# Two images' recurrences overlapped across a step, x streamed, and a maximum spread by a matmul with ones

**Profile.** How to read it: one execution, slowest core, us unless ns; L and a number is a source line. 1 busy time by engine, 2 the same in 40 slices (tenths; PEclk the granted TensorE clock), 3 DMA queues, 4 the chain that set the end, 5 groups by cost and what they waited for, 6 DMA issues and landing times.

```text
span 2082.9 us, 28640 instructions
## 1 busy us (share of the span) xinstructions
PE 1611.3 (77%) x9844; PEld 1085.4 (52%) x9844; DVE 1540.5 (74%) x2752; ACT 1103.9 (53%) x1906; POOL 43.4 (2%) x53
## 2 busy tenths in 40 slices
PE   0898877898779977888778987798778987796054
PEld 0885674457634675456744676346754567342011
DVE  5224698957977599856979579875898579774976
ACT  1312646646555556546555566554565565553564
POOL 4000000000000000000000000000000000000000
PEclk9999989999889989899989999899888998898556
DMA  3112000120001100220001200111002200010000
GB/s 81 40 33 60 24 26 11 49 57 9 24 24 40 54 9 24 59 58 8 24 11 49 59 9 24 27 50 41 9 24 59 57 9 9 14 31 15 0 0 30
DMA packets 35391, 64.72 MB, mean 31 GB/s; under 512 B 11040, under 2 KB 17984, under 8 KB 33600
## 3 DMA queue, kind: packets, MB, share of 16 engines
q1 hardware_dynamic: 35232, 62.71, 11.0%
HBM read 14.17 MB, written 12.58 MB: 13 GB/s over the span
## 4 chain that ended last, share of the span: by engine, by line
PE 35%; issue 27%; DVE 22%; ACT 13%; SPq 1%; DMA 1%; DVEq 0%; POOL 0%; ACTq 0%; POOLq 0%
PE bank L461 20%; PE bank L453 5%; ACT bx L770 3%; ACT ax L771 3%; PE bank L503 3%; DVE q_run L1091 2%; DVE ex L1098 2%; DVE p_run L1102 2%; ACT bx L774 2%; DVE bx L1094 2%; DVE v_acc L923 2%; ACT ax L775 2%; PE bank L574 1%; DVE p_run L1107 1%; DVE q_run L1096 1%
## 5 line engine op out<-in xcount | busy, mean ns | idle before, releaser
L461 PE MATMUL bank<-wq_a,x_a 128*128 128x192 f16 (+1 forms) x2376 | 453.7, 259 | 36.8 <-DVE cols L1202 30.0
L461 PE MATMUL bank<-wq_b,x_b 128*128 128x192 f16 (+1 forms) x2376 | 453.0, 259 | 0.0
L677 ACT ACTIVATE qkT<-bank,pix_mask 128x192 f32<-128x192 f32 (+1 forms) x264 | 105.9, 414 | 341.6 <-PE bank L461 341.6
L461 PEld LDWEIGHTS bank<-wq_a,x_a 128*128 128x128 f16 (+1 forms) x2376 | 248.7, 105 | 50.5 <-DVE cols L1202 30.1
L503 PE MATMUL bank<-qkT 128*96 128x192 f32 x528 | 143.6, 355 | 145.0 <-ACT qkT L677 145.0
L461 PEld LDWEIGHTS bank<-wq_b,x_b 128*128 128x128 f16 (+1 forms) x2376 | 247.5, 104 | 11.7 <-issue 9.3
L461 PE MATMUL bank<-v_a,a_a 128*96 128x512 f16 x576 | 225.8, 392 | 0.0
L461 PE MATMUL bank<-v_b,a_b 128*96 128x512 f16 x576 | 224.0, 389 | 0.0
L565 PE MATMUL bank<-hbuf,par 96*96 96x512 f32 x128 | 90.0, 842 | 161.5 <-DVE hbuf L1049 101.0
L1091 DVE TENSOR_TENSOR_SCAN q_run<-ax,q_run,bx 96x512 f32<-96x512 f32 x128 | 158.8, 1270 | 19.7 <-ACT ax L775 19.0
L1123 DVE TENSOR_TENSOR_SCAN o_run<-cols,o_run,kv 96x512 f32<-96x512 f32 x128 | 157.2, 1268 | 0.0
(11 more groups left out here) (161 smaller groups left out, 2998.7 us busy)
## 6 DMA issues: line engine op xcount, KB each, us to landing
x_b<-x_a SPq DMA_DIRECT2D x32, 195.0 KB, 2.5
x_c<-low SPq DMA_DIRECT2D x96, 65.0 KB, 2.0
xs<-x SPq DMA_DIRECT2D x8, 768.0 KB, 5.3
xs<-x SPq DMA_DIRECT2D x16, 384.0 KB, 4.5
out<-xs SPq DMA_DIRECT2D x8, 768.0 KB, 4.3
out<-xs SPq DMA_DIRECT2D x16, 384.0 KB, 4.0
v_b<-v_a SPq DMA_DIRECT2D x16, 195.0 KB, 2.5
v_c<-low SPq DMA_DIRECT2D x48, 65.0 KB, 2.0
```

The lines of the kernel that those rows point to most:

```text
L461: mm = pe.matmul(dst, stationary, moving, start=(i == 0), stop=(i == n - 1))
L677: act.activation(qkT[0:m, i % QRING, :], QBANK[RING.index(("q", i)) % 3][0:m, 0:QK], ACT.Copy, scale=pix_mask[0:m, i:i + 1]).then_inc(qk_e ...
```

**Starting point.**

| | us |
|---|---|
| median of 3 runs | 2087.6 |
| lowest, highest | 2083.7, 2087.61 |
| the profiled execution, its own time | 2085.18 |
| its span in the profile | 2082.9 |

**Reference program.**

```python
def reference(x, ...):                      # x: [8, 96, 64, 64]
    x = x + L0(_gn(x), ...)                 # conv attention block
    x = x + L1(_gn(x), ...)                 # bidirectional WKV block
    return x

# L0 (the part that reaches the output)
qkv = dwconv3x3(conv1x1(x, w_qkv), w_qkv_dw)
q, k, v = split(qkv); q, k = l2norm(q), l2norm(k)        # over the 4096 pixels
attn = softmax(einsum('bhds,bhes->bhde', q, k) * temperature)
out  = conv1x1(einsum('bhde,bhes->bhds', attn, v), w_proj)
vf   = dwconv3x3(conv1x1(out, w_kv), w_kv_dw)[second half]
outf = conv1x1(einsum('bhde,bhes->bhds', attn, vf), w_projf)

# L1
k, v, r = xs @ Wk.T, xs @ Wv.T, xs @ Wr.T                # xs: [b, 4096, 96]
x_bi = 0.5 * (wkv_scan(k, v) + flip(wkv_scan(flip(k), flip(v))))
h = layernorm_over_channels(sigmoid(r) * x_bi) * ln_g + ln_b
out = h @ Wo.T
# wkv_scan, one step per pixel: a running maximum o, and sums p, q scaled by it
no = max(o, u + k);  y = (e^(o-no) p + e^(u+k-no) v) / (e^(o-no) q + e^(u+k-no))
no2 = max(w + o, k); p = e^(w+o-no2) p + e^(k-no2) v;  q = e^(w+o-no2) q + e^(k-no2)
```

**Patch.**

- The pairs of the recurrence begin at slots 8, 16, 23, 30, 37, 45, 52 and 60, so that an image's recurrence runs over into the next step (a step has 60 slots). A step then holds three images: L0 of t, L1 of t-1, and the end of L1 of t-2. The last step has L1 of image 7 with the end of L1 of image 6.
- The second group norm is spread over slots 0 to 5; the scaled weights of r are made apart, at slot 20. Each pair's k and v are projected just ahead of it, over two banks in turn where it was four; k and v of two images share one ring in `kv`.
- x of the next image comes in pairs of chunks through a small ring (`xst`), once for the statistics and once for the split; x is loaded a third time whole, into `xs`, for the sums. Statistics, split and puts are spread over slots 10 to 58.
- The depthwise taps of v go in four parts, one a slot, and the sums of p stand one slot behind those of q.
- The largest entry of the attention matrices is spread over the partitions by a matmul of ones with a diagonal matrix and a maximum on VectorE, in place of GpSimd's all-reduce.
- The loop runs over two images a turn.

```diff
-UNIT_SLOT = [2, 3, 15, 16]
-TAP_SLOT = [8, 21]
-BESIDE = dict(pairs=[4, 8, 15, 20, 25, 30, 36, 41], max=0, exp=3, scan=6, den=7, y=8, r=8, gate=9,
+PERIOD = SLOTS + 1
+UNIT_SLOT = [7, 8, 19, 20]
+TAP_SLOT = [11, 25]
+TAP_PARTS = 4
+BESIDE = dict(pairs=[8, 16, 23, 30, 37, 45, 52, 60], max=0, exp=3, scan=6, sums=7, den=7, y=8, r=8, gate=9,
               centre=10, square=11, var=12, rstd=13, norm=13, wo=14, last=15)
-ALONE = dict(pairs=[4, 9, 14, 19, 24, 30, 37, 44], max=0, exp=3, scan=6, den=7, y=8, r=8, gate=9,
+ALONE = dict(pairs=[8, 16, 21, 26, 31, 37, 44, 51], max=0, exp=3, scan=6, sums=7, den=7, y=8, r=8, gate=9,
              centre=10, square=11, var=12, rstd=13, norm=13, wo=14, last=15)
...
-STATS_OUT, STATS_MID = 43, 50
-MEAN_SLOT, VAR_SLOT = 51, 52
-SPLIT_SLOT = 53
+GN2 = dict(stats=0, mean=1, spread=2, var=2, scale=3, bias=4, copied=5, r=20)
+STREAM = 2
+STATS_SLOT = [10, 17, 27, 33]
+LOAD_SLOT = [2, 4, 12, 19, 29, 35, 49, 52]
+KEEP_SLOT = 22
+MEAN_SLOT, VAR_SLOT = 44, 45
+SPLIT_SLOT = [47, 48, 50, 51, 53, 54, 56, 57]
...
@@ project_kv (TensorE)
                 if n == 0:
-                    pe.wait_ge(kvr_ready, b + 1)
-                if n == 3:
-                    pe.wait_ge(bias_sb, b + 1)
-                if n >= 4:
-                    pe.wait_ge(kv_evac, 2 * NCH * b + n - 3)
-                pe.matmul(bank[4 + n % 4][0:C, :], kvr_scaled[:, which * C:(which + 1) * C], xslot(b, chunk),
+                    pe.wait_ge(kvr_ready, 2 * b + 1)
+                if n < 2 and before(b):
+                    pe.wait_ge(ln_var, NCH * b - 3 + n)
+                if n >= 2:
+                    pe.wait_ge(kv_evac, 2 * NCH * b + n - 1)
+                if n in (4, 5) and before(b):
+                    pe.wait_ge(ln_var, NCH * b - 5 + n)
+                pe.matmul(bank[4 + n % 2][0:C, :], kvr_scaled[:, which * C:(which + 1) * C], xslot(b, chunk),
                           start=True, stop=True).then_inc(kv_proj, 1)
...
@@ step (TensorE)
-                        if KV_SLOT <= slot < KV_SLOT + NCH // 2:
-                            for n in range(4):
-                                project_kv(b1, 4 * (slot - KV_SLOT) + n)
+                        for n in range(2 * NCH):
+                            if slot == times["pairs"][n // 4] - 2 + n % 4 // 2:
+                                project_kv(b1, n)
+                    if b2 is not None:
+                        recurrence(b2, slot + PERIOD, BESIDE, b1)
+                    if b1 is not None:
                         recurrence(b1, slot, times)
...
@@ largest (TensorE; VectorE; GpSimd)
+                if slot == ATT["largest"]:
+                    pe.wait_ge(amax_ready, b + 1)
+                    pe.matmul(AMAX[0:C, :], ones[0:C, 0:C], rk_diag[:], start=True, stop=True).then_inc(amax_all, 1)
...
+                    dve.tensor_scalar(rk_diag[:], ident, att[:, 9:10], None, ALU.mult).then_inc(amax_ready, 1)
                     dve.wait_ge(amax_all, b + 1)
+                    dve.tensor_reduce(att[:, 10:11], AMAX[0:C, :], AX, ALU.max).then_inc(amax_sb, 1)
...
-                if slot == ATT["largest"]:
-                    pool.wait_ge(amax_ready, b + 1)
-
-                    pool.tensor_tensor(pool_junk[:], minus_half, minus_half, ALU.mult)
-                    pool.partition_all_reduce(att[:, 10:11], att[:, 9:10], C, RMAX).then_inc(amax_all, 1)
...
@@ the loop (every engine)
-            step(0, None, 1)
-            step(1, 0, 2)
-            with pe.Fori(2, B - 1) as t:
-                step(t, t - 1, t + 1)
-            step(B - 1, B - 2, None)
-            step(None, B - 1, None)
+            step(FIRST[0], None, None, FIRST[1])
+            step(FIRST[1], FIRST[0], None, FIRST[2])
+            with pe.Fori(2, B - 2, 2) as t:
+                for k in range(2):
+                    step(Image(t + k, k), Image(t + k - 1, 1 - k), Image(t + k - 2, k), Image(t + k + 1, 1 - k))
+            step(FIRST[B - 2], FIRST[B - 3], FIRST[B - 4], FIRST[B - 1])
+            step(FIRST[B - 1], FIRST[B - 2], FIRST[B - 3], None)
+            step(None, FIRST[B - 1], FIRST[B - 2], None)
```

More of the change, by code:

```diff
@@ L107, with ring, __init__, __add__ @@
 ATT = dict(norms=34, logits=35, softmax=36, factors=37, taps=37, matrices=38, largest=39, split=40)
-LOAD_OUT, LOAD_MID = BESIDE["pairs"][HALF], store_slots(BESIDE)[0] + 1
-STATS_OUT, STATS_MID = 43, 50
-MEAN_SLOT, VAR_SLOT = 51, 52
-SPLIT_SLOT = 53
-ORDER = [c for j in range(HALF) for c in (j, NCH - 1 - j)]
+GN2 = dict(stats=0, mean=1, spread=2, var=2, scale=3, bias=4, copied=5, r=20)
[5 more added lines that the diff above has]
+SPLIT_SLOT = [47, 48, 50, 51, 53, 54, 56, 57]
+ORDER = [c for j in range(HALF) for c in (j, NCH - 1 - j)]
+def ring():
+    items = [item for i in range(NQ) for item in
+             [("q", i)] + [("g", 0)] * (i == 1) + [("v", u) for u in range(UNITS) if UNIT_SLOT[u] == i]]
+    where, before_it, last, free = {}, {}, {}, [0, 1, 2]
+    for item in items:
+        if item == ("g", 0):
+            bank = 2
+        else:
+            busy = last.get(2) == ("g", 0) and item[0] == "q" and item[1] <= GN2["copied"]
+            bank = min((k for k in range(3) if not (busy and k == 2)), key=lambda k: items.index(last[k]) if k in last else -1)
+        before_it[item], last[bank], where[item] = last.get(bank), item, bank
+    return where, before_it
+RING_BANK, RING_BEFORE = ring()
+class Image:
+    def __init__(self, n, parity):
+        self.n, self.parity = n, parity
+    def __add__(self, k):
+        return self.n + k
+    def __sub__(self, k):
+        return self.n - k
+    def __mul__(self, k):
+        return self.n * k
+    __radd__, __rmul__ = __add__, __mul__
 def at(slot, times, event, first=0):
@@ L251, in xslot, with xin, st_value, kplane @@
         def xslot(b, chunk, n=1):
[L253 to L258, removed]
+            o = (b.parity * NCH + chunk) * CHUNK
+            return xs[:, o:o + n * CHUNK]
+        def xin(b, chunk):
+            if not before(b):
+                return xslot(b, chunk)
+            o = chunk % (2 * STREAM) * CHUNK
+            return xst[:, o:o + CHUNK]
+        def st_value(b, n):
+            return 16 * (NCH // STREAM * (b - 1) + n // 2 + 1)
         def chunk_of(j, d):
             return j if d == 0 else NCH - 1 - j
-        def kslice(which, chunk, d):
-            v = kv[:, which, chunk * CHUNK:(chunk + 1) * CHUNK]
+        def kplane(b, which, chunk):
+            o = (chunk + HALF * b.parity) % NCH * CHUNK
+            return kv[:, which, o:o + CHUNK]
+        def kslice(b, which, chunk, d):
+            v = kplane(b, which, chunk)
             return v[:, ::-1] if d else v
@@ L324, in build @@
         SETUP_DVE = 17
+        FIRST = [Image(n, n % 2) for n in range(B)]
         block = ctx.enter_context(nc.Block())
@@ L391, in block1, with step @@
                 if slot == store_slots(times)[1]:
-                    sp.wait_ge(fin, lnu(b + 1, HALF, 0))
+                    sp.wait_ge(fin, NCH * (b + 1))
+                    store(b, 2)
                     store(b, 1)
[L394 to L403, removed]
+            def step(b0, b1, b2, bn):
                 times = BESIDE if b0 is not None else ALONE
@@ L407, in step @@
                         block0(b0, slot)
+                        if slot == KEEP_SLOT and before(b0):
+                            load_kept(b0, b2)
+                    if b2 is not None:
+                        block1(b2, slot + PERIOD, BESIDE)
                     if b1 is not None:
@@ L463, in accumulate, with bank_free, v_unit @@
                     mm.then_inc(done, 1)
[L465 to L476, removed]
+            def bank_free(b, item, b1):
+                older = RING_BEFORE[item]
+                if older == ("g", 0):
+                    if b1 is not None:
+                        pe.wait_ge(bias_sb, b1 + 1)
+                elif older is None:
+                    if before(b):
+                        pe.wait_ge(x1_ready, NCH * b)
+                elif older[0] == "q":
+                    pe.wait_ge(qk_evac, NQ * b + older[1] + 1)
+                else:
+                    pe.wait_ge(v_evac, UNITS * b + older[1] + 1)
+            def v_unit(b, u, b1):
                 r0, r1 = band_rows(u)
@@ L784, in step @@
                     if b1 is not None:
-                        if KV_SLOT <= slot < KV_SLOT + NCH // 2:
-                            for n in range(4):
-                                evacuate_kv(b1, 4 * (slot - KV_SLOT) + n)
+                        for n in range(2 * NCH):
+                            if slot == times["pairs"][n // 4] - 1 + n % 4 // 2:
+                                evacuate_kv(b1, n)
+                    if b2 is not None:
+                        recurrence(b2, slot + PERIOD, BESIDE)
+                    if b1 is not None:
                         recurrence(b1, slot, times)
@@ L795, in _ @@
             for i in range(NCH):
-                split_x(0, i)
+                split_x(FIRST[0], i)
```

(49 more changed lines are left out.)

222 lines of the change are left out of this document (137 added, 85 removed).

**Effect.** The kernel now needs 2.7% more time.

The change made the kernel slower: 2140.86 us (median of 4 runs, 2139.93 to 2146.11) against 2085.65 us for the kernel before, run beside it. The ratio is 1.0271, 95% interval 1.0255 to 1.0286. The profiled execution's span is 2144.0 us, against 2082.9 us.

The account below looks back on a forecast made before the run. The bound was the step running one image's conv block beside the previous image's recurrence, with gaps from uneven stages. Seven steps give 105 us, the tail costs 25: 2087.6 - 105 + 25 = 2008 us, range 1930 to 2080 us.

Parts of the forecast that it names:

- the sum by stages: Step of two blocks: 9, 3 and 3 us off its stages, 15 us of 243, towards 228; seven steps give 105 us.
- the end: Tail after the steps: some 30 us of added VectorE work, part filling gaps, so it grows by about 25 us.
- The stage with the q,k chunks: First 119 us of the step: falls by some 9 us, as two of six recurrence pairs are taken out.
- The stage of the attention matrices: Stage of the step with the attention matrices: falls by 3 us, as the all-reduce goes.
- The turn: Turn between steps: falls by 3 us, as the norm's chain is spread over slots; the older image's work runs there.
- VectorE's uneven load: Step's gaps come from uneven stages: VectorE works 99.1 us in the first 119 us, only 13.5 in the last 29.
- The floor: Step of 243 us: it moves towards 228 us, with a floor of 200 us by TensorE's busy time.
- The extra loads of x: Loads of x in the step: they cost nothing, as DMA is busy 12% of the step.
- The all-reduce: GpSimd's all-reduce in the attention matrices' stage: its removal takes 3 us off that stage in each step.
- The way named for the other side: In-order engines wait at two k, v banks: steps stay at 242 us, longer tail, 2112 us; slower given 0.17.

**Why the prediction was wrong.**

**The main cause of the outcome: the run-over has its price at the end, and the steps did not earn it.** From the last output matmul to the end the kernel took 195.1 us before and 252.4 us after. These 57.3 us are nearly all of the 61.1 us between the two profiled executions (55.2 us between the medians, 2085.65 and 2140.86 us). What image 7 of 8 left over comes ahead of the first pair of image 8 in VectorE's queue: VectorE came to that pair 13.9 us after the last output matmul before, and 48.0 us after. All that lies ahead of that stretch grew by 3.8 us in sum.

The run-over by itself does not explain it, since taking it out did not bring the time back. With nothing run over, k and v projected early and all else of the change kept, the last stretch took 188.6 us, but a step 256.0 us against 241.7 us before the change, and the kernel 2165.8 us. Against that kernel the run-over saves 31.1 us in the second step, 9.5 us in each of five, 5.5 us in the eighth, and costs 63.8 us at the end: a net gain, 24.9 us by the medians. It is the rest of the new layout, 14.3 us a step, that used up what the run-over gave. 7.0 us of them went when the next image's group norm and splits stood late again, and the kernel without run-over then took 2124.6 us, still 38.9 us above the one before the change. The other 7.3 us stay open: fewer banks for k and v, taps in parts, sums a slot later and the norm over slots weren't tried apart.

**The step that failed is the sum by stages, 15 us off each step of two blocks.** The mean of the five middle ones became 4.8 us longer (246.5 against 241.7 us). By the profiled executions, seven steps were to give 105 us and all steps together took 3.8 us more, a miss of 108.8 us; the end was to cost 25 us and cost 57.3 us, a miss of 32.3 us. Per stage:

- The stage with the q,k chunks was to fall by 9 us, as two of six pairs leave it. It did so once: in the second step, where no older image runs over, it went from 119.4 to 109.0 us, with VectorE's work down from 94.87 to 70.69 us. In the later steps the end of the older image takes the place. VectorE's work there is 101.33 us against 94.87 us, TensorE's 113.85 us against 97.19 us, and the stage grew by 9.0 us. The prediction counted what leaves the stage, and put what comes in at nothing.
- The stage of the attention matrices was to fall by 3 us and fell by 19.0 us: 13.2 us of TensorE's work and 5.6 us of its idle time left it.
- The output stage stood in no term of the sum, and grew by 8.6 us. It had been the one full stage (TensorE idle 4.8 of 60.9 us); its idle time is now 15.7 us. TensorE waits 8.1 us there for VectorE's sums of output chunks, which stand behind scans, and 7.5 us for the mean and variance of the next image, which moved up from slots 51 and 52 to 44 and 45.
- The turn was to fall by 3 us, as the norm's chain was spread out. It grew from 0.9 to 7.1 us. In the step looked at, TensorE waits 5.4 us for the sum of the last output chunk: the last output matmul ended at 1406.1 us, and VectorE took up the sum at 1412.41 us, after 6 us of the recurrence. With the normalisation of a pair a slot later the turn was 2.9 us.

So the idle time was moved, not removed: 42.3 us of TensorE's in a step before, 46.1 us after. The forecast read VectorE's uneven load as the cause of the gaps. The runs speak for engines that wait for one another in a ring. With a third bank for the output chunks the wait of 8.1 us went, and one of 10.3 us came up at the next matmul that needs VectorE (17.3 us slower in all); with the normalisation a slot later VectorE's wait for the inverse deviation fell by 5.0 us, and the step by 2.1 us.

**The floor was read as room.** A step of 243 us with 200 us of TensorE's work has 43 us between them, and 15 us of these were taken as gain. No row showed which wait would end last once work was moved.

**The end was forecast at +25 us and measured +57.3 us.** The mechanism was right. The work term was a little small: 30 us against 37.0 us of VectorE's (142.60 to 179.58 us). The larger miss was that a part was to fill gaps; instead VectorE's idle time grew by 20.3 us. Its waits there for the layer norm's inverse deviation went from 24.1 to 39.4 us, and those for k and v from 7.1 to 19.5 us. First before, then after:

```profile
DVE sq L1043 <- ACT sq L729: 24.1, 3, 10.6
DVE o_run L1115 <- ACT kv L667: 7.1, 1, 7.1
```

```profile
DVE sq L1163 <- ACT sq L823: 39.4, 5, 11.3
DVE o_run L1242 <- ACT kv L761: 19.5, 2, 10.2
```

With k and v of two pairs projected earlier in the last step alone the kernel took 2128.9 us, 11.9 us less, so that part came from projecting just in time.

**The extra loads of x** were to cost nothing. DMA's share rose from 12% to 17% in a step. Among VectorE's and TensorE's waits listed for a step none is for a load; no run tried the stream by itself.

**The all-reduce** was to give the 3 us of the matrices' stage, seven times. Alone in the kernel before, the matmul of ones gave 7.2 us in all (2078.7 against 2085.9 us), 6.5 us of them in the first step (207.3 to 200.8 us), and the five middle steps stayed at 241.6 us: beside a recurrence the wait was hidden.

**The way named for the other side** was steps that stay as they are by new waits at the two banks of k and v, a longer end, 2112 us. In sum the steps came near that, 3.8 us more in all, but the waits that it named are small: TensorE waits 4.7 us a step for the copies of k and v, against 13.5 us for the sums of output chunks. Its end, the same +25 us, was 32 us too short. The chance given to slower was 0.17.

**What to carry to other kernels.**

Before work is moved from a stage where an engine waits to one where it doesn't, write down for each stage the work and the idle time of both engines, and move only into idle time: here the one full stage was left out of the sum and grew by 8.6 us. Count what a shift brings into a stage as well as what it takes out. A shift of work over the border of a loop is paid for once, after the last turn, where nothing covers it: 63.8 us here, against 31.1 us in the step that only hands work on and 9.5 us in each of five middle ones. Change the order in one respect at a time; of the parts of this change that were timed alone or in groups, only the matmul of ones made the kernel faster than it was (2078.7 against 2085.9 us).

**What the runs showed that was not expected.**

- One more PSUM bank made the kernel slower by 17.3 us (2158.2 us): TensorE ran ahead with output chunks, and its queue then stood 10.3 us at the centring matmul, for a product of VectorE's.
- VectorE left a ready sum of 0.74 us lying for 6.3 us, from the end of the last output matmul at 1406.1 us to 1412.41 us, while it worked through the recurrence that stood ahead in its queue. The Trainium skill, "TensorE: Matmul & The Clock Gate", "Architectural detail: the array is 16× 32×32, not 1× 128×128", says that ScalarE and VectorE take their instructions strictly in order; this trace agrees.
- The same edit (norm and splits of the next image later) gained 41.2 us without the run-over (2165.8 to 2124.6 us) and lost 36.6 us with it (2140.9 to 2177.5 us). The two kernels also differ in the places of the pairs and of k and v. The worth of a place in the order can't be read without the rest of the order.
- In the last stretch before and after, TensorE's granted clock was 0.60 in the mean, with TensorE busy 70.0 of 195.1 and 100.5 of 252.4 us, against 0.90 to 0.94 in the q,k and output stages of the two kernels. So the lower of its two levels, 1.2 GHz, prevailed there, and a part of the 30.5 us of busy time that came in is owed to it; how much, no row shows.
